# The shared expert in transposed form, spread over other steps, in a fused attention and mixture-of-experts layer

**Profile.** How to read it: one execution, slowest core, us unless ns; L and a number is a source line. 1 busy time by engine, 2 the same in 40 slices (tenths; PEclk the granted TensorE clock), 3 DMA queues, 4 the chain that set the end, 5 groups by cost and what they waited for, 6 DMA issues and landing times.

```text
span 286.5 us, 5529 instructions
## 1 busy us (share of the span) xinstructions
PE 227.9 (80%) x1709; PEld 187.4 (65%) x1709; DVE 195.7 (68%) x566; ACT 123.5 (43%) x288; POOL 71.8 (25%) x90
## 2 busy tenths in 40 slices
PE   6988686959977997599869476987988999999600
PEld 2552454838855885477637255877978999999500
DVE  6674857674868797867644548868769777775356
ACT  4344622433554454346335434364543556555200
POOL 6021110011110110051002400453412454444472
PEclk9999995697999999899979957895999999999955
DMA  6999723873594015422302311251352243421093
GB/s 192 362 336 336 199 69 111 257 219 113 158 244 152 0 30 155 148 77 63 121 2 72 102 61 53 69 143 34 107 161 78 78 126 114 121 71 34 12 317 113
DMA packets 29973, 37.33 MB, mean 130 GB/s; under 512 B 4067, under 2 KB 24804, under 8 KB 29946
## 3 DMA queue, kind: packets, MB, share of 16 engines
q1 hardware_dynamic: 24234, 28.89, 34.5%
q0 software_dynamic: 1872, 4.23, 4.2%
q10 hardware_dynamic: 3840, 3.86, 4.1%
HBM read 16.60 MB, written 14.86 MB: 110 GB/s over the span
## 4 chain that ended last, share of the span: by engine, by line
PE 47%; DVE 22%; DMA 9%; issue 8%; SPq 5%; POOL 4%; ACT 4%; POOLq 0%; ACTq 0%; DVEq 0%
PE ST L1060 9%; PE A L1060 5%; SPq L430 4%; PE Y L1060 4%; PE Y L1113 3%; DVE rowmax L864 3%; PE TB L1060 3%; PE SQ L1099 3%; PE BB L1060 2%; POOL xs L511 2%; PE SQ L1238 2%; PE ST L1080 2%; PE SQ L1095 2%; DMA rows<-ys 2%; PE ST L1029 2%
## 5 line engine op out<-in xcount | busy, mean ns | idle before, releaser
L864 DVE TENSOR_REDUCE rowmax<-SQ 128x2 f32<-128x256 f32 (+1 forms) x64 | 34.5, 551 | 13.6 <-PE SQ L1099 13.4
L595 ACT ACTIVATE PR<-ST 128x384 f32<-128x384 f32 x64 | 31.0, 491 | 28.3 <-PE ST L1080 27.7
L1099 PE MATMUL SQ<-arena_lo,arena_hi 126*128 126x256 f32 (+1 forms) x128 | 30.9, 331 | 0.0
L548 POOL DMA_INDIRECT ys<-V,target x23 | 22.4, 973 | 26.6 <-DVE target L1012 22.7
L1080 PE MATMUL ST<-arena_hi,arena_lo 128*128 128x256 f32 (+1 forms) x128 | 28.1, 302 | 0.0
L511 POOL DMA_INDIRECT xs<-rows,slot x16 | 16.6, 1037 | 42.7 <-DVE slot L831 39.1
L1095 PE MATMUL SQ<-mask_b,ident_b 128*128 128x256 bf16 x64 | 19.5, 304 | 7.0 <-DVE rowmax L864 3.9
L674 ACT ACTIVATE ra<-ST 128x176 f32<-128x176 f32 x39 | 12.4, 318 | 27.3 <-PE ST L1060 27.3
L523 POOL TENSOR_TENSOR ra<-ra,rb 128x256 f32<-128x256 f32 x8 | 7.8, 970 | 60.6 <-DVE rb L909 60.6
L1099 PEld LDWEIGHTS SQ<-arena_lo,arena_hi 126*128 126x128 f32 x128 | 22.3, 218 | 0.1
L1080 PEld LDWEIGHTS ST<-arena_hi,arena_lo 128*128 128x128 f32 x128 | 20.4, 200 | 1.0
(11 more groups left out here) (239 smaller groups left out, 668.1 us busy)
## 6 DMA issues: line engine op xcount, KB each, us to landing
wstage<-in_w SPq DMA_DIRECT2D x14, 352.0 KB
xs<-gb_bc SPq DMA_DIRECT2D x9, 520.0 KB, 9.2
xs<-gb_bc ACTq DMA_DIRECT2D x7, 520.0 KB, 4.2
PR<-xs SPq DMA_DIRECT2D x19, 130.0 KB, 2.1
arena_hi<-qk_hi SPq DMA_DIRECT2D x16, 128.0 KB, 3.2
arena_lo<-qk_hi SPq DMA_DIRECT2D x16, 128.0 KB, 3.0
spread<-mods SPq DMA_DIRECT2D x4, 384.0 KB, 3.7
wstage<-in_wmod SPq DMA_DIRECT2D x1, 1024.0 KB, 7.1
```

The source lines that it names most:

```text
L548: G.indirect_dma_start(out=ys[:, :], out_offset=bass.IndirectOffsetOnAxis(ap=target[:, j % XR:j % XR + 1], axis=0), in_=yrow[:, j % YR, :] ...
L595: nc.scalar.activation(PR[:, n % PSLOTS, :], ST[n % 2][:, 0:3 * P], ACT.Exp, scale=D ** -0.5)\
L864: VE.tensor_reduce(rowmax[:, t, col:col + 2], src, AX.X, ALU.max).then_inc(S["sq_free"], 1)
L1099: last = M(bk[:, e, 0:(t + 1) * P], unit(0, b, c)[0:Q_ROWS, at + t * P:at + (t + 1) * P], unit(1, b, c)[0:Q_ROWS, at:at + (t + 1) * P], st ...
```

**Old kernel.**

| | us |
|---|---|
| timed, median of 3 (289.5 to 290.41) | 290.25 |
| the profiled execution | 288.28 |
| its span in the profile | 286.5 |
| TensorE matmul busy | 227.9 (80%) |
| VectorE busy | 195.7 (68%) |
| ScalarE busy | 123.5 (43%) |
| GpSimd busy | 71.8 (25%) |

**Computes.**

```python
# per batch (4 batches of 256 tokens, 256 channels); sa..gb from silu(c) @ wmod
h = layernorm(x) * (1 + ca) + sa
x = x + ga * attention(h)            # 16 heads of 16, rope, causal
h = layernorm(x) * (1 + cb) + sb
probs = softmax(h @ gate_w.T)        # 8 experts, top 2 of them per token
y  = sum over the top 2 of prob * ((silu(h @ w1.T) * (h @ w3.T)) @ w2.T)   # hidden 176
hs = silu(h @ sw1.T) * (h @ sw3.T)   # shared expert, hidden 352, all tokens
x = x + gb * (y + hs @ sw2.T)
```

**Change tried.** The shared expert is computed transposed. A unit is one batch (256 tokens) with a chunk of the 352 hidden rows (128, 128 and 96), so there are 12 units instead of 16 halves. The weights are the stationary operand of the up product and the normed tokens the moving one; the hidden tile comes out with hidden rows on the partitions, so it needs no transpose and is split from SBUF. The down product sums the three chunks of a batch in one bank, two token tiles beside each other, and one VectorE operation and one GpSimd addition of 512 columns end a batch. Nine units stand ahead of the routed tiles, three of them at steps 57, 59 and 61, within the last batch's attention, six at the odd steps 65 to 75, between its back pieces; the last batch's three stand after the routed tiles. They use the SQ banks for the up product and BB for the down product, so the gate moves to A. The back pieces of the last two batches have other steps; the routed tiles begin at step 86. The parts of w13 come at steps 50 to 62, those of w2 at 64, 70, 82 and 84.

```diff
-BACK_THIRD = {**BACK_AT, "n_turn1": 26, "proj1": 28, "stats": 29, "norm": 30, "h2_turn": 33, "gate": 34, "g_turn": 35,
-              "route": 35, "rank": 37, "send0": 39, "send1": 39, "send2": 41, "send3": 41}
-BACK_LAST = {"y_out0": 10, "y_out1": 18, "spread": 18, "y_turn0": 19, "n_turn0": 19, "y_turn1": 21, "proj0": 21,
-             "n_turn1": 21, "proj1": 22, "stats": 22, "norm": 23, "h2_turn": 24, "gate": 25, "g_turn": 26,
-             "route": 26, "rank": 27, "send0": 27, "send1": 29, "send2": 28, "send3": 28}
+BACK_THIRD = {"y_out0": 10, "y_out1": 18, "spread": 18, "y_turn0": 19, "n_turn0": 21, "y_turn1": 22, "proj0": 23,
+              "n_turn1": 24, "proj1": 25, "stats": 25, "norm": 26, "h2_turn": 28, "gate": 30, "g_turn": 31,
+              "route": 31, "rank": 40, "send0": 40, "send1": 41, "send2": 42, "send3": 43}
+BACK_LAST = {"y_out0": 10, "y_out1": 17, "spread": 17, "y_turn0": 18, "n_turn0": 19, "y_turn1": 20, "proj0": 21,
+             "n_turn1": 21, "proj1": 23, "stats": 23, "norm": 24, "h2_turn": 27, "gate": 29, "g_turn": 30,
+             "route": 30, "rank": 34, "send0": 34, "send1": 34, "send2": 35, "send3": 35}
...
-JOBS = STEPS * B + 4
+JOBS = STEPS * B
...
 PARTS_W = [("w13", slot, None) for slot in range(W13_EARLY)] + \
-          [("w2s", k, range(EXPERTS, WAYS)) for k in range(2)] + \
+          [("w2s", 0, None)] + \
           [("w13", slot, None) for slot in range(W13_EARLY, WAYS)] + \
           [("w2", k, range(q, q + 4)) for k in range(2) for q in range(0, EXPERTS, 4)]
-EARLY_W = W13_EARLY + 2
+EARLY_W = W13_EARLY + 1
+LATE_W = EARLY_W + WAYS - W13_EARLY
...
-NJOBS = NTILES * SHARED + ETILES
-LATE = 1
-
-
-def shared_half(n):
+CHUNKS = [(0, P), (P, P), (2 * P, SHARED * HIDDEN - 2 * P)]
+SH = len(CHUNKS)
+EARLY_B = 3
+EARLY_SHARED = EARLY_B * SH
+NJOBS = B * SH + ETILES
+EXPERTS_AT = JOBS + 22
+
+
+def shared_unit(n):
 
     late = n - ETILES
-    return n if n < (NTILES - LATE) * SHARED else late if late >= (NTILES - LATE) * SHARED else None
+    return n if n < EARLY_SHARED else late if late >= EARLY_SHARED else None
 
 
 def expert_tile(n):
 
-    return n - (NTILES - LATE) * SHARED if shared_half(n) is None else None
-
-
-LAST = JOBS + NJOBS + 3
+    return n - EARLY_SHARED if shared_unit(n) is None else None
+
+
+DOWN = "down"
+
+
+def down_lag(n):
+
+    return 2 if shared_unit(n) is None or n >= EARLY_SHARED else 3
+
+
+def job_step(n):
+
+    if n < EARLY_SHARED:
+        return JOBS + (2 * n - 7 if n < SH else 2 * n - 5 if n < 3 * SH else 2 * n - 3)
+    return EXPERTS_AT + n - EARLY_SHARED
+
+
+LAST = job_step(NJOBS - 1) + 4
...
-    return -5 + 8 * n if n < EARLY_W else STEPS * B + 1 + 2 * (n - EARLY_W)
+    if n < EARLY_W:
+        return -5 + 8 * n
+    return STEPS * 3 + 2 + 3 * (n - EARLY_W) if n < LATE_W else STEPS * B + (0, 6, 18, 20)[n - LATE_W]
...
+        def up_bank(n):
+
+            unit_n = shared_unit(n)
+            return SQ[n % 2] if unit_n is not None and unit_n < EARLY_SHARED else ST[n % 2]
...
-                    nc.scalar.activation(gated[:, n % 2, :], ST[n % 2][:, 0:HIDDEN], ACT.Silu).then_inc(S["gated_ready"], 1)
+                    if expert_tile(n) is None:
+                        size = CHUNKS[shared_unit(n) % SH][1]
+                        nc.scalar.activation(gated[0:size, n % 2, :], up_bank(n)[0:size, 0:T], ACT.Silu)\
+                          .then_inc(S["gated_ready"], 1)
+                    else:
+                        nc.scalar.activation(gated[:, n % 2, 0:HIDDEN], ST[n % 2][:, 0:HIDDEN], ACT.Silu)\
+                          .then_inc(S["gated_ready"], 1)
                 for n in jobs_at(step, 1):
-                    act.wait_ge(S["w_full"], n + 1)
                     if n >= 2:
                         act.wait_ge(S["down_full"], n - 1)
+                    if expert_tile(n) is None:
+                        size = CHUNKS[shared_unit(n) % SH][1]
+                        act.wait_ge(S["hid_ready"], n + 1)
+                        nc.scalar.copy(hid_s[0][0:size, n % 2, :], hid[0:size, n % 2, :]).then_inc(S["hid_hi"], 1)
+                        continue
...
+                        low(hid_s[1][0:size, n % 2, :], hid[0:size, n % 2, :], hid_s[0][0:size, n % 2, :])\
+                            .then_inc(S["hid_split"], 1)
+                        continue
...
-                        VE.tensor_tensor(shared_y[:, i % 2, :], Y[:, 0:C], gb_bc[:, i // TILES, :], ALU.mult)\
+                        else:
+                            dve.wait_ge(S["shared_added"], b)
+                        VE.tensor_tensor(shared_y, BB[:, :].rearrange("p (t n) -> p t n", t=TILES),
+                                         gb_bc[:, b, :].unsqueeze(1).to_broadcast([P, TILES, C]), ALU.mult)\
                           .then_inc(S["shared_out"], 1)
...
             def job_up(n):
                 j = expert_tile(n)
-                if n == 0:
-                    pe.wait_ge(S["p_exp"], B * HEADS)
-                    pe.wait_ge(S["part_ready"], EARLY_W)
                 if n >= 2:
                     pe.wait_ge(S["hid_ready"], n - 1)
                 if j is None:
-                    i = shared_half(n) // SHARED
-                    pe.wait_ge(S["t_free"], T_TURN["back", "h2_turn", i // TILES] + 1)
-
-                    def lhs(part, k):
-                        return h2(part, i // TILES)[:, k, i % TILES * P:(i % TILES + 1) * P]
-                else:
-                    if j == 0:
-                        pe.wait_ge(S["experts_ready"], 2)
-                    ways.append(nc.tensor.value_load(e_of[0:1, j:j + 1], min_val=0, max_val=EXPERTS - 1))
-                    pe.wait_ge(S["xt_ready"], j + 1)
-
-                    def lhs(part, k):
-                        return xt_p[part][:, j % XT, k, :]
-                three(ST[n % 2][:, 0:2 * HIDDEN], lhs, lambda part, k: up_weights(n, part, k), KC).then_inc(S["u_full"], 1)
+                    if n == 0:
+                        pe.wait_ge(S["sq_free"], B * STEPS)
+                        pe.wait_ge(S["part_ready"], EARLY_W)
+                    b, chunk = divmod(shared_unit(n), SH)
+                    pe.wait_ge(S["t_free"], T_TURN["back", "h2_turn", b] + 1)
+                    lo, size = CHUNKS[chunk]
+                    for w in range(2):
+
+                        def weights(part, k):
+                            at = (2 * k + w) * SHARED * HIDDEN + lo
+                            return arena_p[part][:, at:at + size]
+                        last = three(up_bank(n)[0:size, w * T:(w + 1) * T], weights, lambda part, k: h2(part, b)[:, k, :], KC)
+                    last.then_inc(S["u_full"], 1)
+                    return
+                if j == 0:
+                    pe.wait_ge(S["p_exp"], B * HEADS)
+                    pe.wait_ge(S["experts_ready"], 2)
+                    parts_ready(pe, len(PARTS_W))
+                ways.append(nc.tensor.value_load(e_of[0:1, j:j + 1], min_val=0, max_val=EXPERTS - 1))
+                pe.wait_ge(S["xt_ready"], j + 1)
+
+                def up_weights(part, k):
+
+                    lo = SHARED * W13_COLS + k * 2 * HIDDEN
+                    return arena_p[part][:, lo:][:, bass.ds(ways[j] * W13_COLS, 2 * HIDDEN)]
+                three(ST[n % 2][:, 0:2 * HIDDEN], lambda part, k: xt_p[part][:, j % XT, k, :], up_weights, KC)\
+                    .then_inc(S["u_full"], 1)
 
             def job_turn(n):
+                if expert_tile(n) is None:
+                    return
                 pe.wait_ge(S["hid_ready"], n + 1)
-                if n >= 2:
-                    pe.wait_ge(S["hid_split"], n - 1)
-                else:
-                    pe.wait_ge(S["sq_free"], B * STEPS)
+                pe.wait_ge(S["hid_split"], n - 1)
                 for k in range(2):
                     last = TR(SQ[n % 2][0:HALF, k * P:(k + 1) * P], hid[:, n % 2, k * HALF:(k + 1) * HALF], ident_f[:, :])
                 last.then_inc(S["w_full"], 1)
@@ -1241,29 +1300,30 @@
             def job_down(n):
                 j = expert_tile(n)
                 pe.wait_ge(S["hid_split"], n + 1)
-                if n == 0:
+                if j is None:
+                    b, chunk = divmod(shared_unit(n), SH)
+                    size = CHUNKS[chunk][1]
+                    if chunk == 0:
+                        pe.wait_ge(S["b_free"], len(B_TURN))
+                        if b:
+                            pe.wait_ge(S["shared_out"], b)
+                        if b == EARLY_B:
+                            pe.wait_ge(S["xt_ready"], ETILES)
+                    for t in range(TILES):
+                        last = three(BB[:, t * C:(t + 1) * C],
+                                     lambda part, k: hid_s[part][0:size, n % 2, t * P:(t + 1) * P],
+                                     lambda part, k: w2s_p[part][0:size, chunk, :], 1,
+                                     first=(chunk == 0 and t == 0), last=(chunk == SH - 1), skip=True)
```

(84 more changed lines are left out.)

72 lines of the change are left out of this document (36 added, 36 removed).

**Forecast.** From attention's end the kernel was taken as a chain of dependences, then a TensorE queue. The terms -9 + 7 - 2 + 0.5 = -3.5 took 290.25 to 286.7 us, range 280 to 293.5.

**Outcome.** Run time went up by 3.6%.

The changed kernel takes 300.10 us (median; 299.46 to 302.23) against 289.99 of the kernel before on the same chips: ratio 1.0362, 95% interval 1.0306 to 1.0418. It is 10.1 us slower. The profiled execution took 299.46 us, with a span of 297.7 against 286.5, so 11.2 more.

A forecast was written before the change was run, and what follows sets the result against it.

The forecast's parts named there:

- +7 for the attention: Last batch's attention: three units' 6.4 of TensorE, six table loads (7.7), five weight splits and third batch's tighter chain lose 7 us.
- -9 for the last chain: Last batch's chain: six early units (12.8 us of TensorE) replace 14 shared halves (26.7), 14 less; 9 of it comes back.
- -2 for earlier weight loads: First routed down product, taken to be held until 215.97 by the last weight load: issuing it earlier gives 2 us back.
- +0.5 for the late units: Past the routed tiles: two ups of 1.42 instead of 0.98 plus 0.22 before the last routed down product, 0.5 us more.

**Why the prediction of 286.7 us was wrong.**

It was forecast faster by 3.5 us and came out slower by 10.1 (300.10 against 289.99). The main cause is that the change put work into the last batch's attention, where there was no room for it, and took it mostly from a place where it had cost little. Three units of the shared expert with their table loads, weight splits and an earlier placing of the third batch's back pieces all went into the last attention steps. From the exponential of step 53 to that of step 63, the last one, the kernel takes 28.3 us instead of 14.3. In the second part of this stretch, from step 57 on, TensorE was already busy for 5.46 of 5.78 us before; ScalarE, at 3.61 of 5.78, had room until the table loads came.

**The sum that was measured.** Between the two profiled executions (spans of 286.5 and 297.7) the last attention values start 10.9 later. From there to the last batch's slots it takes 0.5 more, from the slots to the first routed up product 0.8 more, over the routed tiles 1.0 less, and to the end the same: 11.2 in all. The prediction had +7 for the attention, -9 for the last chain, -2 for earlier weight loads and +0.5 for the late units.

**What makes up the 14.0.** Kernels between the two split it, each by this stretch alone.
- With the three units' products and the moved weight splits, but no table loads between the exponentials and the third batch's back pieces at their old steps, 14.3 becomes 19.9: 5.6. TensorE is then busy for 11.06 of 11.8 us from step 57 on.
- The silu's table loads, added to that: 19.9 becomes 23.6, 3.7. ScalarE is then busy for 14.97 of 15.6 us.
- The third batch's new steps, on top: 23.6 becomes 28.3, 4.7.

In another order the same 14.0 splits otherwise. The third batch's new steps alone, put into the kernel before: 14.3 becomes 21.1, 6.8. The rest of the change with the three units kept out of the attention: 22.1, 1.0 more. The three units there with Exp for Silu: 23.9, 1.8 more, with TensorE busy for 12.25 of 12.30 us from step 57 on. The table loads: 28.3, 4.4 more. So the products cost 1.8 to 5.6, the loads 3.7 to 4.4 and the new steps 4.7 to 6.8, depending on what stands there already, as one wait hides another.

What a part costs in the stretch is also not what it costs the kernel. With the third batch's old steps alone restored, the stretch fell by 4.7, but the chain behind grew by 5.7 and the kernel took 302.71 us, 2.6 more. With Exp for Silu in the three units alone it took 297.88, 2.2 less; with the last weight loads issued earlier alone, 297.54, 2.6 less. With the three together, and Exp in a fourth unit too, it took 290.39 us, 9.7 less, where the three differences add up to 2.2. Taken by the ratios to the kernel before, which was timed beside each of these, the 9.7 is 8.1. So the slowdown is nearly gone without these three, and no single one of them explains it.

**The step on the attention: right kind, too small.** The prediction took 7 lost there, from six table loads (7.7 us), 6.4 of products, weight splits and the third batch's tighter steps. The last attention values start at 174.08 instead of 163.2, 10.9 later. That is less than 14.0 because in the kernel before those values also stood 3.9 us behind the last exponential, waiting for the third batch's rows, and in the changed kernel 0.5. The prediction let the parts hide one another more than they did.

**The step that failed: 9 us back from the last chain.** The prediction counted 14 shared halves, 26.7 us of TensorE, in the last chain, against six units, 12.8. The halves had really run elsewhere. The windows view shows it (stretch, length, busy us of PE, PEld, DVE, ACT, POOL, then clock, DMA share and GB/s). Kernel before, the attention's steps 57 to 63, then from the last attention values to the slots and on to the first routed up product:

```profile
153.61:159.39 5.78, 5.46 (x64) 4.08 (x61) 3.38 (x13) 3.61 (x9) 3.01 (x4) 1.00 0.16 52
...
163.20:196.75 33.55, 25.53 (x181) 22.17 (x182) 23.40 (x88) 16.50 (x37) 6.67 (x8) 0.76 0.29 82
196.75:212.50 15.75, 15.60 (x100) 14.82 (x99) 11.82 (x34) 5.93 (x15) 6.46 (x7) 0.85 0.39 110
```

Changed kernel, the attention's end, and the wait behind the slots:

```profile
157.00:174.00 17.00, 12.77 (x124) 10.66 (x122) 9.02 (x22) 15.39 (x24) 5.73 (x6) 1.00 0.25 76
208.17:224.78 16.61, 1.37 (x5) 0.58 (x5) 5.96 (x21) 2.87 (x4) 4.25 (x4) 0.50 0.33 100
```

In the kernel before only five of the 14 halves had their down product ahead of the slots at 196.75. Seven had it between the slots and the first routed up product, while the rows were scattered and loaded back and the last weights arrived, and two among the first routed tiles. TensorE was busy for 15.60 of 15.75 us in that wait, at little cost: in the changed kernel with earlier weight loads and nothing to fill the wait it still took 12.9 us, so the filling cost at most some 3. In the chain itself stood eight up products, six pairs of transposes and five down products: 8 x 0.98 + 6 x 0.22 + 5 x 0.71 = 12.7 us. In the changed kernel there are six units and one down product left over from the attention, 12.8 + 0.7 = 13.5. So nothing was taken out of the chain. From the last attention values to the slots it takes 34.1 us (174.08 to 208.17) against 33.6. The wait is still there (16.6 against 15.8), but TensorE idles in it: 1.37 busy of 16.61.

Nor would taking more out have given it all back. Leaving out two thirds of the six units' products, 8.5 us of TensorE, brought the chain down by 2.2 and the kernel by 2.9, while the granted clock in the chain fell from 0.86 to 0.72. With the three units taken out of the attention and put behind the ranking, all work kept, the attention fell from 28.3 to 22.1 us and the kernel took 296.86 us, 3.2 less (1.9 by the ratios).

**The 2 us for earlier weight loads did not come.** Only some loads moved. The last one is still issued behind SyncE's wait for the scattered rows, at 217.43, and its split ends at 223.66, just ahead of the first routed up product at 224.78. The change also made that up product wait for the last weight part. In the kernel before only the first routed down product waited for it; the up product stood at 212.55, ahead of the split at 213.68. With the last two parts at steps 76 and 79 instead of 82 and 84, and nothing else changed, the wait fell by 3.7 and the kernel by 2.6, to 297.54. The reading behind the term was off too: the product at 215.97, taken for a routed one that the load had held, was a shared one.

**The 0.5 for three late units** cannot be told apart. From the first routed up product to the copy of the last routed tile it takes 54.0 against 55.0, but before, two early halves still ended in this stretch, and after, its first products ran slow. The end behind it takes 18.9 in both, so the rest of the late units does lie beside the last scatter and the loads back.

**The transposed form itself** is lighter, as reckoned: TensorE's busy time fell by 6.4 us. It bought no time, because TensorE's busy time was not short where it fell.

**Table loads and the clock.**
- Silu and Exp alternate, and each change shows a load of 1.28 us. The Trainium skill, "ScalarE: Activation LUTs", section "Table sets: the hidden batching unit", asks to batch activation calls by set and not by function. The trace agrees that the alternation costs: without the six loads the attention was 3.7 to 4.4 us shorter, and the kernel, where they alone were taken out, 2.2.
- Behind the hole in TensorE's work the first routed tile's six up products took 2.12 us, the second's 1.76 and the third's 0.98, with a granted clock of 0.50 in the hole, the 1.2 GHz level. The Trainium skill, "TensorE: Matmul & The Clock Gate", section "HAM oscillation — how this bites in real kernels", says that idle gaps between matmuls bring the slow clock; the trace agrees. The two slow groups of products cost 2.12 + 1.76 - 2 x 0.98 = 1.9 us.

What stays open: why the same placing of the third batch's pieces costs 5.75 us in the kernel before (4.2 by the ratio) and saves 2.6 in the changed one (5.2 by the ratios) is explained only in part (the old steps bring two more table loads, 2.6 us, into the last chain of the changed kernel). How the lengths of attention and chain trade against each other (without the table loads, with the units out of the attention, and with the last weights earlier, the chain behind came out 2.5, 6.9 and 2.5 us longer) was measured but not followed wait by wait. The weight splits that moved into the attention were never taken out alone; the 1.0 above holds them and the last batch's other steps together.

**What to carry to other kernels.**

Before taking filling work out of a stretch, find out where it runs by its start times, not by the step that it is written at: here filling that sat in a DMA wait was nearly free, and three units of it cost up to 5.6 us in a stretch where TensorE was already full. Work of another activation set between the activations of a steady loop adds two table loads each time; six of them, 7.7 us of ScalarE, cost 3.7 to 4.4 here. A piece that is written ahead of what it needs makes everything behind it on its engine wait. And where several waits lie beside each other, taking them out one by one says little of what they cost together: here 2.2 us against 9.7.

**What the runs showed of the hardware that was not expected.**

- A change of activation set cost no more than the load in these traces: in the changed kernel the silu starts at 165.57 and lasts 0.38, the load starts at 165.97, the next exponential at 167.26, 1.29 behind the load's start. The Trainium skill, "ScalarE: Activation LUTs", section "What ACT_TABLE_LOAD costs", gives about 1.28 for the load and about 1.38 more for a drain; no such drain is seen here, and the measurement decides.
- Costs in one stretch neither simply added nor simply hid: leaving out 4.2 us of TensorE from three units took 0.9 off the last steps with the table loads in place, while the three units' whole products, with the moved weight splits, lengthened the attention by 5.6 without them.
